# A relational graph network on one core: column tiles for ScalarE in layer one, and more of them in the later layers

## The edit

The constants, the owners' lists, and three functions change:

- `COLUMNS` gives ScalarE column tiles over 12 groups in layer one and over 6 in the later layers; VectorE's are spread over 16 groups in the later layers in place of 24. This makes 16 tiles for ScalarE in layer one, and 33 for ScalarE and 12 for VectorE in a later layer.
- ScalarE's own row tiles in layer one, with `gather_rows`, their registers and their semaphores, are gone.
- SyncE keeps 14 row tiles in layer one and has 13 in a later layer, at other groups.
- In layer one the turned cells all go to `ps_r[0]`, and the turned column tiles to `ps_r[1]`. On PE, `look_up` stands before `turn`.

```diff
--- before.py
+++ after.py
@@ -36,9 +36,8 @@
 NQ = NT // GT
 FREES = 2
 LOADS = 8
-SYNC_TILES = 14
-SPACE = 24
-COLUMNS = {"act": (GT - 2, (0, 12)), "dve": (GT - 3, (0, 24))}
+SYNC_TILES = (14, 13)
+COLUMNS = {"act": (GT - 2, (12, 6)), "dve": (GT - 3, (0, 16))}
 TURN, LAND, USE = 2, 4, 8
 WIN = 16
 KEYS = R * WIN
@@ -82,10 +81,8 @@
 
 def owners(kind):
 
-    at = spread(20, NQ - 6, SYNC_TILES) if kind else [14, 24] + spread(G + 2, NQ - 10, SYNC_TILES - 2)
+    at = spread(16, NQ - 14, SYNC_TILES[1]) if kind else [14, 24] + spread(G + 2, NQ - 10, SYNC_TILES[0] - 2)
     owned = {q * GT + GT - 1: "sync" for q in at}
-    if kind == 0:
-        owned.update({q * GT + GT - 2: "act_rows" for q in range(G, NQ - 8, SPACE)})
     for who in COLUMNS:
         owned.update({tile: who for tile, _ in column_tiles(who, kind)})
     return owned
@@ -266,7 +263,6 @@
         sync_idx_in = pair("sync_idx_in")
         sync_rows_in = pair("sync_rows_in")
         act_idx_in = pair("act_idx_in")
-        act_rows_in = pair("act_rows_in")
         act_cols_ready = sem("act_cols_ready")
         act_cols_turned = sem("act_cols_turned")
         act_cols_in = sem("act_cols_in")
@@ -331,9 +327,10 @@
 
         banks = ps_r + ps_a + ps_o
 
-        def turned_cols(who, n):
-
-            return {"act": ps_w, "dve": ps_r}[who][n % 2][:, 0:P]
+        def turned_cols(who, n, kind):
+
+            bank = {"act": ps_w, "dve": ps_r}[who][n % 2] if kind else ps_r[1]
+            return bank[:, 0:P]
 
         block = ctx.enter_context(nc.Block())
 
@@ -715,7 +712,7 @@
 
             def land_columns(n, tile):
                 take(dve, dve_cols_turned)
-                nc.vector.tensor_copy(ring[:, tile // GT % G, tile % GT, :], turned_cols("dve", n))\
+                nc.vector.tensor_copy(ring[:, tile // GT % G, tile % GT, :], turned_cols("dve", n, 1))\
                   .then_inc(dve_cols_in, 1)
 
             idx_of = [dve.alloc_register(f"dve_idx_done{b}") for b in range(2)]
@@ -921,31 +918,13 @@
             count_of = load_passes(act)
 
             idx_of = [act.alloc_register(f"act_idx_done{b}") for b in range(2)]
-            rows_of = [act.alloc_register(f"act_rows_done{b}") for b in range(2)]
-            for reg in idx_of + rows_of:
+            for reg in idx_of:
                 act.reg_mov(reg, 0)
 
             def row_numbers(tile, b):
                 act.reg_add(idx_of[b], idx_of[b], 16)
                 act.dma_start(act_row_idx[0:1, b, :], src[tile * P:(tile + 1) * P].rearrange("(o e) -> o e", o=1))\
                    .then_inc(act_idx_in[b], 16)
-
-            def gather_rows(source, n, tile, e):
-
-                b, q, t = n % 2, tile // GT % G, tile % GT
-                if e == 0:
-                    rows_before, idx_now = act.snap(rows_of[b]), act.snap(idx_of[b])
-                    act.reg_add(rows_of[b], rows_of[b], P * 16)
-                    if n >= 2:
-                        act.wait_ge(act_rows_in[b], rows_before)
-                    act.wait_ge(act_idx_in[b], idx_now)
-                    act.sem_inc(act_step, 1)
-                    take(act, act_step)
-                node = load_value(act, act_row_idx[0:1, b, e:e + LOADS], 0, N - 1,
-                                  "the graph's edges join its nodes")
-                for j in range(LOADS):
-                    act.dma_start(ring[e + j:e + j + 1, q, t, :], source[bass.ds(node[j], 1), :])\
-                       .then_inc(act_rows_in[b], 16)
 
             def dve_row_numbers(tile, b):
                 act.dma_start(dve_row_idx[0:1, b, :], src[tile * P:(tile + 1) * P].rearrange("(o e) -> o e", o=1))\
@@ -965,9 +944,9 @@
                 if e + LOADS == P:
                     ins.then_inc(act_cols_ready, 1)
 
-            def land_columns(n, tile):
+            def land_columns(n, tile, kind):
                 take(act, act_cols_turned)
-                nc.scalar.copy(ring[:, tile // GT % G, tile % GT, :], turned_cols("act", n)).then_inc(act_cols_in, 1)
+                nc.scalar.copy(ring[:, tile // GT % G, tile % GT, :], turned_cols("act", n, kind)).then_inc(act_cols_in, 1)
 
             def turned(q, bank):
 
@@ -996,12 +975,11 @@
 
             def layer_sums(kind):
                 look = kind == 0
-                tiles = [i for i in range(NT) if OWNERS[kind].get(i) == "act_rows"]
                 mine = column_tiles("act", kind)
                 dves = column_tiles("dve", kind)
                 with act.Fori(0, count_of):
                     act.sem_inc(root_added, 1)
-                    for b, tile in enumerate((tiles + [tile for tile, _ in mine])[0:2]):
+                    for b, tile in enumerate([tile for tile, _ in mine[0:2]]):
                         row_numbers(tile, b)
                     for b, (tile, _) in enumerate(dves[0:2]):
                         dve_row_numbers(tile, b)
@@ -1013,13 +991,7 @@
                         if q + 1 < NQ:
                             evacuate(q + 1, kind)
                         if look and 1 <= q and q - 1 + AHEAD < NQ:
-                            turned(q - 1 + AHEAD, ps_r[(q - 1 + AHEAD) % 2])
-                        for n, tile in enumerate(tiles):
-                            for k in range(P // LOADS):
-                                if tile // GT - G + 1 + k * 3 // 2 == q:
-                                    gather_rows(x, n, tile, k * LOADS)
-                                    if k + 1 == P // LOADS and n + 2 < len(tiles):
-                                        row_numbers(tiles[n + 2], n % 2)
+                            turned(q - 1 + AHEAD, ps_r[0])
                         for n, (tile, at) in enumerate(mine):
                             for k in range(P // LOADS):
                                 if at[k] == q:
@@ -1027,15 +999,11 @@
                             if at[-1] == q and n + 2 < len(mine):
                                 row_numbers(mine[n + 2][0], n % 2)
                             if at[-1] + LAND == q:
-                                land_columns(n, tile)
+                                land_columns(n, tile, kind)
                         for n, (tile, at) in enumerate(dves):
                             if at[-1] + LAND == q and n + 2 < len(dves):
                                 dve_row_numbers(dves[n + 2][0], n % 2)
 
-                    if tiles:
-                        rows_now = [act.snap(reg) for reg in rows_of]
-                        for b in range(2):
-                            act.wait_ge(act_rows_in[b], rows_now[b])
                     act.sem_inc(sync_pass_open, 1)
                     take(act, sums_ready[1])
 
@@ -1227,19 +1195,19 @@
             for reg in done_of:
                 pe.reg_mov(reg, 0)
             rows_of = {who: [pe.alloc_register(f"{who}_needed{b}") for b in range(2)]
-                       for who in ("sync", "act_rows")}
+                       for who in ("sync",)}
             for regs in rows_of.values():
                 for reg in regs:
                     pe.reg_mov(reg, 0)
-            rows_in = {"sync": sync_rows_in, "act_rows": act_rows_in}
+            rows_in = {"sync": sync_rows_in}
             cols_ready = {"act": act_cols_ready, "dve": dve_cols_ready}
             cols_turned = {"act": act_cols_turned, "dve": dve_cols_turned}
             cols_in = {"act": act_cols_in, "dve": dve_cols_in}
             cols = {"act": act_cols, "dve": dve_cols}
 
-            def turn_columns(who, n):
+            def turn_columns(who, n, kind):
                 take(pe, cols_ready[who])
-                nc.tensor.transpose(turned_cols(who, n), cols[who][:, n % 2, :], ident[:, :])\
+                nc.tensor.transpose(turned_cols(who, n, kind), cols[who][:, n % 2, :], ident[:, :])\
                   .then_inc(cols_turned[who], 1)
 
             def sum_edges(q, kind):
@@ -1299,11 +1267,11 @@
                         for who in COLUMNS:
                             for n, (_, at) in enumerate(column_tiles(who, kind)):
                                 if at[-1] + TURN == q:
-                                    turn_columns(who, n)
-                        if look and 1 <= q and q - 1 + AHEAD < NQ:
-                            turn(q - 1 + AHEAD, ps_r[(q - 1 + AHEAD) % 2])
+                                    turn_columns(who, n, kind)
                         if look and 2 <= q and q - 2 + AHEAD < NQ:
                             look_up(q - 2 + AHEAD)
+                        if look and 1 <= q and q - 1 + AHEAD < NQ:
+                            turn(q - 1 + AHEAD, ps_r[0])
                     if look:
                         pe.sem_inc(windows_free, 1)
```

## The computation

```python
def _rgcn_layer(x, src, dst, edge_type, W, W_root, b):
    n = x.shape[0]
    out = x @ W_root + b
    x_src = x[src]
    for r in range(R):
        mask = (edge_type == r).astype(x.dtype)
        agg = jax.ops.segment_sum(x_src * mask[:, None], dst, num_segments=n)
        cnt = jax.ops.segment_sum(mask, dst, num_segments=n)
        mean = agg / jnp.maximum(cnt, 1.0)[:, None]
        out = out + mean @ W[r]
    return out
...
h = x
for i in range(L):
    h = _rgcn_layer(h, src, dst, edge_type, Ws[i], W_roots[i], bs[i])
    if i < L - 1:
        h = jax.nn.relu(h)
return _layernorm(x + h, axis=-1)
```

## The kernel as it stood

| | us |
|---|---|
| median of 3 runs | 3166.51 |
| profiled execution | 3171.93 |
| its span, first to last instruction | 3170.1 |

### Its profile

The page is one execution under the profiler, slowest core; times in us unless marked ns, Lnnn a source line. Parts: engine busy times, 40 slices in busy tenths (PEclk is TensorE's granted clock), DMA queues, the critical chain, the costliest instruction groups (busy, mean ns, idle before and its releaser), DMA issues. The chain is left out here.

```text
span 3170.1 us, 85791 instructions
## 1 busy us (share of the span) xinstructions
PE 2080.0 (66%) x13052; PEld 1904.3 (60%) x13052; DVE 1498.6 (47%) x7818; ACT 995.7 (31%) x5111; POOL 2285.6 (72%) x2413
## 2 busy tenths in 40 slices
PE   7977777777777566555665665656656655655666
PEld 6866666666666555555655555545555655555556
DVE  5545444545444344445444444434444444444444
ACT  1132222222222243333333333224333333333323
POOL 6647777777777477777777777747777777777773
PEclk6578888988887687787677777778777777788778
DMA  3112222222222322222222222222222222222222
GB/s 104 49 34 56 56 56 56 56 56 56 55 56 55 83 55 55 55 55 55 55 55 55 55 55 55 55 83 55 56 55 55 55 55 55 55 55 55 55 80 80
DMA packets 119471, 185.19 MB, mean 58 GB/s; under 512 B 46075, under 2 KB 77482, under 8 KB 118922
## 3 DMA queue, kind: packets, MB, share of 16 engines
q0 software_dynamic: 76736, 157.31, 19.1%
q1 hardware_dynamic: 40026, 21.85, 2.5%
q10 hardware_dynamic: 2160, 0.56, 0.1%
HBM read 169.93 MB, written 9.60 MB: 57 GB/s over the span
## 5 line engine op out<-in xcount | busy, mean ns | idle before, releaser
L478 POOL DMA_INDIRECT ring<-node_table,src_t x1588 | 1506.7, 949 | 539.7 <-issue 387.4
L1265 PE MATMUL ps_a<-onehot,ring 128*128 128x128 f32 x4992 | 889.0, 333 | 946.2 <-DMA ring<-node_table,src_t 709.0
L1265 PEld LDWEIGHTS ps_a<-onehot,ring 128*128 128x128 f32 x4992 | 764.6, 234 | 1023.0 <-DMA ring<-node_table,src_t 710.2
L688 DVE TENSOR_SCALAR onehot<-iota,key,weight 128x128 f32<-128x128 f32 x2496 | 880.6, 365 | 940.2 <-DVEq L302 934.0
L478 POOL DMA_INDIRECT ring<-in_x,src_t x810 | 776.4, 959 | 299.0 <-issue 187.5
L1275 PE MATMUL ps_o<-sums,w_rel 128*128 128x128 f32 x4992 | 908.2, 359 | 61.1 <-PEq L302 61.1
L1275 PEld LDWEIGHTS ps_o<-sums,w_rel 128*128 128x128 f32 x4992 | 888.5, 276 | 70.1 <-issue 70.0
L993 ACT COPY sums<-ps_a 128x512 f32<-128x512 f32 x624 | 365.7, 586 | 1713.7 <-ACTq L302 1651.8
L964 ACT COPY act_cols<-h_t 128x1 f32 x4096 | 435.7, 187 | 118.9 <-issue 92.9
L699 DVE TENSOR_TENSOR out_t<-out_t,ps_o 128x16 f32 x2496 | 434.6, 174 | 56.0 <-DVEq L302 41.6
L712 DVE COPY dve_cols<-h_t 128x1 f32 x2048 | 245.5, 154 | 198.9 <-DVE out_t L699 102.3
(11 more groups left out here) (148 smaller groups left out, 503.0 us busy)
## 6 DMA issues: line engine op xcount, KB each, us to landing
ring<-node_table SPq DMA_DIRECT2D x3584, 0.5 KB
ring<-in_x SPq DMA_DIRECT2D x1792, 0.5 KB
ring<-node_table,src_t POOLq DMA_INDIRECT x1588
ring<-in_x ACTq DMA_DIRECT2D x1024, 0.5 KB
ring<-in_x,src_t POOLq DMA_INDIRECT x810
node_table<-ring SPq DMA_DIRECT2D x24, 256.0 KB
out_rows<-ring SPq DMA_DIRECT2D x12, 256.0 KB
w_rel<-in_L_gnn_Ws SPq DMA_DIRECT2D x3, 512.0 KB, 4.1
```

What stands on the lines that cost most here:

```text
L478: nc.gpsimd.indirect_dma_start(out=ring[:, q % G, t, :], out_offset=None, in_=source, in_offset=bass.IndirectOffsetOnAxis(ap=src_t[:, q * ...
L688: ins = nc.vector.tensor_scalar(onehot[:, b, t, :], iota_1[:, :], key[:, col:col + 1], weight[:, col:col + 1], ALU.is_equal, ALU.mult)
L1265: ins = nc.tensor.matmul(ps_a[b][:, t * KEYS:(t + 1) * KEYS], ring[:, q % G, t, :], onehot[:, b, t, :], start=True, stop=True)
```

## Timing with the edit

New time over old: 0.9818, so faster.

The changed kernel takes 3108.57 us as the median of four runs (3106.42 to 3109.17), the kernel before 3165.32 beside it; the ratio is 0.9818, with a 95% interval of 0.9806 to 0.9829. The forecast was 3107.5. The profiled execution takes 3109.0 us, its span is 3107.2: 62.9 us under the profiled execution before, where 59.0 were forecast; between the medians it is 56.8.

A forecast was written before the change was run, and what follows sets the result against it. GpSimd, issuing one gather every 1.25 us, was taken to pace nearly everything; 8.8 us in layer one plus 50.2 later took 3171.9 profiled to 3112.9, as a median 3107.5, with an 8-in-10 range of 3100 to 3130.

The forecast's parts named there:

- GpSimd paces, and a gather not made is worth its period: All layers: GpSimd stays pacer, 7 fewer gathers save 8.8 us, twice 20 save 50.2; chance 0.85.
- The sum: Whole kernel: 8.8 us in layer one plus 50.2 in the later layers, 59.0 us saved.
- The gather's period: GpSimd: one gather per 1.254 us in later layers, 1.256 in layer one, including a 0.30 us pause.
- ScalarE in the later layers: Column tiles over six groups take 25.5 of 28.0 us, 91% full, hidden; rival that ScalarE paces: 3122 us, chance 0.06.
- the cover: ScalarE, later layers: 2.5 us spare in six groups, 0.16 us per chunk.
- the step that priced the hand-over: ScalarE, later layers: 0.36 us from last copy to next evacuation, making a three-chunk step 4.49 us.
- VectorE and SyncE: VectorE's slots take 3.87 us, under 4.67; SyncE's rows keep reserves of 27 and 20 us; neither costs anything.
- Layer one's thin margin: Layer one: other engines at 3.4 to 4.7 us per group, GpSimd pacing up to 4.28, so the whole 8.8 us is gained.
- the 3.7: Layer one: assumed pace of the other engines, 3.7 us per group.
- The rival: Layer one: the single bank costs up to 0.5 us per group and slows the kernel, 3201 us; chance 0.05.
- The copies against the gathers: Later layers: rival that each added VectorE copy delays a gather 0.154 us, 158 us in all, 3265 us; chance 0.02.

The follow-up runs named there:

- e1: The change in layer one only, later layers as in the kernel before; 3158.9 us, ratio 0.9977 to the kernel before.
- e2: The change in the later layers only, layer one as in the kernel before; 3114.3 us, ratio 0.9838 to the kernel before.
- e3: The kernel before with one bank for layer one's turned cells and the look-up before the turn, ScalarE's row tiles kept; 3176.3 us, ratio 1.0029.
- the four combinations: Layer one with two banks or one, with or without ScalarE's row tiles: 3165 us and 3176.3 with them, 3177.7 and 3176.9 without.
- e7: The changed kernel plus one unused 128x104 32-bit SBUF copy on VectorE in every second slot of the later layers; 3114.4 us.

## Afterwards

### Why the prediction was right

*GpSimd paces, and a gather not made is worth its period.* Shown: pauses of 0.30 us only, 701, 774 and 774 gathers, and each half of the change gains what its gathers cost (e1, e2). The sum came out 3.9 us small against the profiled execution; two terms were mis-sized. The gather's period was taken from an execution in which it was 0.003 us longer than in others with the same 794 gathers (e1) and in the one after the change, which adds some 2.5 us to each layer's gain, and the stretches between the layers and behind the last one were held fixed, where they grew by 1.1, 1.1 and 1.2 us. Between the medians the same sum is 2.2 us large (59.0 against 56.8). That the time itself came within 1.1 us of 3107.5 is in part luck: the kernel before was 1.2 us faster in the runs beside it than in those that the forecast started from.

*ScalarE in the later layers.* Right that its work stays hidden, with the cover too small by the step that priced the hand-over. ScalarE's timeline after, in layer two, beside the earlier trace rows:

```profile
1506.95 0.58 ACT L972 COPY sums<-ps_a 128x512 f32<-128x512 f32 x1
1507.62 0.84 ACT L943 COPY act_cols<-h_t 128x1 f32 x8
1508.93 0.84 ACT L943 COPY act_cols<-h_t 128x1 f32 x8 [0.47 <-issue]
1510.24 0.84 ACT L943 COPY act_cols<-h_t 128x1 f32 x8 [0.47 <-issue]
1511.13 0.58 ACT L972 COPY sums<-ps_a 128x512 f32<-128x512 f32 x1
```

The chunk costs the forecast 1.31 us, but a step of three takes 4.18 us from evacuation to evacuation, not 4.49: where the next evacuation is due already, it follows the last copy by 0.05 us, and the 0.36 taken from a step that had just issued transfers don't occur. Six such steps are 1.9 us shorter. The idle time ahead of the evacuations was forecast at some 0.4 us per group; in 1150 to 2060 us the list of waits has

```profile
ACT sums L972 <- ACTq L298: 153.1, 113, 6.1
```

which is 0.8 us for each of some 195 groups. The five-group version lies between the two prices: 24.3 us for five groups (4.85 each), where 0.36 for the hand-over gives 25.0 and 0.05 gives 23.4.

*VectorE and SyncE.* Neither showed up at the ends, where the last evacuations stand 4.1 to 4.6 us behind the gathers. In the middle of layer one the engines, now faster, ran into SyncE's rows, as the text said; the list of waits over the whole execution has, for the sums' matmuls,

```profile
PE ps_a L1233 <- DMA ring<-in_x,src_t: 86.4, 39, 4.2
...
PE ps_a L1233 <- DMA ring<-in_x: 80.2, 8, 16.4
```

eight waits, 80 us in all, six of them of 11 to 16 us and between 396 and 735 us (32 us before, among them those for ScalarE's own rows), and all of them absorbed by the ring.

*Layer one's thin margin.* The weakest step, and the one that could have turned the result. Forecast were 0.8 us per group won by lifting the transfers from ScalarE, 0 to 0.5 lost at the bank, and 3.7 as the pace. Measured: 0.6 to 0.8 won, 0.1 lost at most without the bursts and 0.3 to 0.5 with them. The pace is 3.4 only in the first 52 groups; from there to group 134, waiting for SyncE's rows, it is 4.35, and 3.98 over all of these, so the 3.7 was too low. Even so the evacuations have caught up with the gathers (less than 6 us behind) at group 134, where it was 179 before; in e3 they never do. The rival was real: the bank alone makes the kernel slower (e3), within the forecast's bounds for it, and it is the removal of the row tiles, in the same change, that pays for it. The prediction added the two effects; the four combinations show that they are not independent, since the bank's price falls when the bursts go.

*The copies against the gathers.* Right to give it little: layers two and three, with 1536 one-column copies of VectorE each, have gathers of 0.946 us, layer one without any 664.27 / 701 = 0.948.

### What to carry to other kernels

When one engine paces by its number of instructions, price an instruction taken from it by its period, pause included, and count only those behind its last long stall; then the question is only which of the helpers is next. Find the helper's limit by its time per unit of the pacer, and check it by one step too far: here ScalarE at six groups per tile is free, at five it costs the whole gain, and the gathers themselves give no warning, because the ring hides the lag until the layer's end. Price two parts of a change together and not only each alone: here a single bank cost 0.3 to 0.5 us per group while its partner was held for 3 us at a time, and 0.1 at most once those bursts were gone.

### What the runs showed of the hardware

*Wide copies on VectorE wait for a gather, and hardly the other way.* In e7 the copy of 128x104 takes from 0.199 to 0.444 us, median 0.207; 20 of 210 take over 0.25, and all of those begin 0.54 to 0.69 us after the start of a gather. Two of them with their gathers:

```profile
2671.63 0.94 POOL L475 DMA_INDIRECT ring<-node_table,src_t  x1 [0.30 <-issue]
2672.18 0.43 DVE L761 COPY looked<-iota 128x104 f32<-128x104 f32 x1
...
2760.73 0.99 POOL L475 DMA_INDIRECT ring<-node_table,src_t  x1 [0.31 <-issue]
2761.36 0.39 DVE L761 COPY looked<-iota 128x104 f32<-128x104 f32 x1
```

All 20 end 0.98 to 1.05 us after the gather's start, 0.03 to 0.04 us behind its end. The 109 copies that begin in the first 0.53 us of a gather, and the 31 that begin 0.86 to 0.94 us after its start, take 0.215 us at most. So the copy waits for something that the gather holds in its later part only. The gathers beside the 20 take 0.94 to 1.01 us, where the median is 0.945; gathers of over 0.97 us occur without such copies too (in the later layers 54 of 1548 in the changed kernel and 77 of 1588 before, against 97 of 1548 in e7).

What the two wait for is inferred. The Trainium skill ("SBUF — State Buffer", section "SBUF: two separate sides") describes a port pair that VectorE and GpSimd share, and that whichever of the two starts first holds for its whole instruction while the other waits. The trace agrees in that the copy waits for a gather begun before it, but not in the gather's holding anything for its whole time; and the loser here is VectorE, by up to 0.24 us, rather than the gather. The one-column copies show nothing of it: 3072 of them take 0.136 to 0.156 us in the changed kernel, 48 of them begun 0.54 to 0.69 us after a gather's start.

*TensorE's clock at a layer's end.* The last product with the weights in layer one took 2.02 us before, at a granted clock of 1.00, and 3.75 us after, at 0.50, the two levels of 2.4 and 1.2 GHz; ahead of both TensorE had done one group's sum and then stood idle 1.15 us, and ahead of that sum it had stood idle under 0.1 us before and 1.58 after:

```profile
1083.78 2.02 PE L1275 MATMUL ps_o<-sums,w_rel 128*128 128x128 f32 x16 [1.15 <-PEq L302]
```

```profile
1071.75 3.75 PE L1243 MATMUL ps_o<-sums,w_rel 128*128 128x128 f32 x16 [1.15 <-PEq L298]
```

That is 1.7 us on the path between two layers, more than the 1.1 us by which that stretch grew. In e1, which has the layer one of the changed kernel, TensorE stood 1.46 and 1.15 us ahead of the same product, took 2.02 us for it at a granted clock of 1.00, and the stretch is 26.8 us in place of 28.4. So it moves between executions and isn't a cost that the change chose.
